# Sums of sorted rows in two PSUM banks, spread over each chunk's step, in a graph layer kernel

### What is the reference?

```python
h = relu(layernorm(x))                                  # 6250 nodes x 256, float32
env = 0.5 * (cos(d * pi / 10) + 1) * (d < 10)           # d: 100000 edge distances
r = exp(-0.5 * ((d[:, None] - centers) / (abs(widths) + 1e-5)) ** 2) * env[:, None]   # 64 wide
r = silu(r @ rbf_w1 + rbf_b1) @ rbf_w2 + rbf_b2         # 64 x 64, 64 x 64
W = silu(r @ filt_w1 + filt_b1)                         # 64 x 256
W = silu(W @ filt_w2 + filt_b2) @ filt_w3 + filt_b3     # 256 x 256, 256 x 256
msg = (h[dst] @ node_w + node_b) * W                    # a row of each edge
agg = segment_sum(msg, src, 6250)
y = layernorm(h + agg) * ln_g + ln_b
out = x + y * sigmoid(y @ gate_w + gate_b)
```

### What was edited?

Sums beside the chunks go through two banks (`cps` and `z1`, so four halves), tile by tile, and stand at several places of the step: two ahead of the first weights, two behind them, four behind layer 3; on VectorE one add stands between other operations at a time. Layer 1 now writes to `z2[0]`, which layer 2 uses too. Layer 2 of a chunk is cut in two: the first 128 columns in step t, the other 128 in step t+1, issued in turn with the first of the next chunk, whose operands lie in the other 64 partitions. Layer 3 is ordered by the halves of its input, and the products of the second pair of tiles move to step t+3. After the chunks, picks are made two quads ahead, and each half of four banks is used by itself. Group borders and quads shift a little (the last sums are 60 quads, not 64); the later counts are spread over steps 8 to 19, which are unrolled; and 49 clearing transfers at the start are issued by SyncE instead of GpSimd. SyncE's reloads of sorted rows are issued between its other loads in an iteration, not after them.

```diff
-ENDS = (23, 37, N_SUPER // 2)
+ENDS = (24, 38, N_SUPER // 2)
...
-QUADS = (112, 72, 64)
+QUADS = (112, 72, 60)
...
+UNROLLED = 5
+AHEAD = 8
...
+        sum_bank = [cps, z1]
...
-            for t in range(8):
+            for t in range(4 * UNROLLED):
...
+            sp.wait_ge(tab_v, 2)
+            sp.wait_ge(zero_fix, 16 * 8)
+            for b in range(NB):
+                first = sp.value_load(zero_a[0:1, b:b + 1], min_val=0, max_val=(N_TILES + 3 * NB - 1) * P)
+                sp.dma_start(by_node[bass.ds(first, P), :], zeros[:]).then_inc(zero_var, 16)
...
-            pool.wait_ge(tab_v, 2)
-            pool.wait_ge(zero_fix, 16 * 8)
-            for b in range(NB):
-                first = pool.value_load(zero_a[0:1, b:b + 1], min_val=0, max_val=(N_TILES + 3 * NB - 1) * P)
-                pool.dma_start(by_node[bass.ds(first, P), :], zeros[:]).then_inc(zero_var, 16)
...
                 act.wait_ge(z1_ready, s + 1)
-                wait_past(act, z2_ready, s * 4 - 4)
+                wait_past(act, z2b_ready, s * 2 - 2)
                 wait_past(act, lo1_ready, s)
-                act.activation(a1, z1[:], ACT.Silu, bias=b1_sb[:])
-                act.activation(a1_p[q][0][:], z1[:], ACT.Silu, bias=b1_sb[:]).then_inc(a1_ready, 1)
+                act.activation(a1, z2[0][:], ACT.Silu, bias=b1_sb[:])
...
             def step(t, n, k, ph_on=False):
                 if exists(t):
-                    for m in range(2):
-                        act.wait_ge(z2_ready, t * 2 + m + 1)
-                        if m == 0:
-                            wait_past(act, z3_ready, t * 2 - 2)
-                        wait_past(act, lo2_ready, t * 2 - 1 + m)
-                        act.activation(a2[m], z2[m][:], ACT.Silu, bias=b23_sb[:, m:m + 1])
-                        act.activation(a2_p[k % 2][0][:, m, :], z2[m][:], ACT.Silu, bias=b23_sb[:, m:m + 1]).then_inc(a2_ready, 1)
+                    act.wait_ge(z2a_ready, t + 1)
+                    wait_past(act, z3_ready, t * 2 - 2)
+                    wait_past(act, lo2a_ready, t)
+                    act.activation(a2[0], z2[0][:], ACT.Silu, bias=b23_sb[:, 0:1])
+                    act.activation(a2_p[k % 2][0][:, 0, :], z2[0][:], ACT.Silu, bias=b23_sb[:, 0:1]).then_inc(a2a_ready, 1)
+                if exists(t - 1):
+                    act.wait_ge(z2b_ready, t)
+                    wait_past(act, z3_ready, t * 2 - 4)
+                    wait_past(act, lo2b_ready, t - 1)
+                    act.activation(a2[1], z2[1][:], ACT.Silu, bias=b23_sb[:, 1:2])
+                    act.activation(a2_p[(k + 1) % 2][0][:, 1, :], z2[1][:], ACT.Silu, bias=b23_sb[:, 1:2]).then_inc(a2b_ready, 1)
...
-                nc.tensor.matmul(z1[:], w1_sb[:], r_in[q][:], start=True, stop=True).then_inc(z1_ready, 1)
-
-            def sums(q, slot, half, bank, free):
-
-                pe.wait_ge(pick_ready, q + 1)
-                pe.wait_ge(add_ready, free)
-                for e in range(2):
-                    i = nc.tensor.matmul(bank[:, e * HID:(e + 1) * HID], pick[slot][:, 2 * half + e, :],
-                                         ph[slot][:, 2 * half + e, 0:HID], start=True, stop=True)
-                i.then_inc(seg_ready, 1)
+                wait_past(pe, a2a_ready, s * 2)
+                nc.tensor.matmul(z2[0][:], w1_sb[:], r_in[q][:], start=True, stop=True).then_inc(z1_ready, 1)
+
+            def sums(tile, i, slot, bank, half, behind):
+
+                if i == 0:
+                    pe.wait_ge(pick_ready, tile[0] + 1)
+                pe.wait_ge(add_ready, tile[1] - i % 2 - behind + 2 + AHEAD)
+                nc.tensor.matmul(bank[:, half * HID:(half + 1) * HID], pick[slot][:, i, :], ph[slot][:, i, 0:HID],
+                                 start=True, stop=True).then_inc(seg_ready, 1)
...
-                def half(i):
+                def some_sums(which):
                     if ph_on:
-                        q = quad(n, 2 * k + i // 2)
-                        sums(q, (2 * k + i // 2) % RING, i % 2, cps, q * 4 + 2 * (i % 2) + 1)
-
+                        for i in which:
+                            q = quad(n, 2 * k + i // 4)
+                            sums((q, q * 4 + i % 4), i % 4, (2 * k + i // 4) % RING, sum_bank[i % 4 // 2], i % 2, 4)
+
+                if exists(t) and k % 2 == 0:
+                    pe.wait_ge(a1_ready, n * 2 + k // 2 + 1)
+                    pe.wait_ge(lo1_ready, n * 2 + k // 2 + 1)
                 if exists(t):
-                    h = k % 2
-                    part = slice(h * R, h * R + R)
-                    q = k // 2
-                    if h == 0:
-                        pe.wait_ge(a1_ready, n * 2 + q + 1)
-                        pe.wait_ge(lo1_ready, n * 2 + q + 1)
-                    for m in range(2):
-                        wait_past(pe, a2_ready, t * 2 - 1 + m)
-                        for term, (wi, ai) in enumerate(TERMS):
-                            i = nc.tensor.matmul(z2[m][:], w23_p[wi][part, m * P:(m + 1) * P], a1_p[q][ai][part, :],
+                    wait_past(pe, a2a_ready, t)
+                if exists(t - 1):
+                    wait_past(pe, a2b_ready, t - 1)
+                for term, (wi, ai) in enumerate(TERMS):
+                    for m, (c, kc, done) in enumerate(((t, k, z2a_ready), (t - 1, (k + 3) % 4, z2b_ready))):
+                        if exists(c):
+                            part = slice(kc % 2 * R, kc % 2 * R + R)
+                            i = nc.tensor.matmul(z2[m][:], w23_p[wi][part, m * P:(m + 1) * P], a1_p[kc // 2][ai][part, :],
                                                  start=term == 0, stop=term == 2)
-                        i.then_inc(z2_ready, 1)
-                half(0)
+                            if term == 2:
+                                i.then_inc(done, 1)
+                some_sums(range(0, 2))
+                c2 = k % 2
+
+                def weights_of(pair):
+                    if not exists(t - 2):
+                        return
+                    if pair == 0:
+                        pe.wait_ge(a3_ready, t * 2 - 2)
+                        pe.wait_ge(lo3_ready, t * 2 - 2)
+                    wait_past(pe, msg_ready, t * 2 - 5 + pair)
+                    for i2 in range(2):
+                        tile = pair * 2 + i2
+                        o = wps[pair][:, i2 * HID:(i2 + 1) * HID]
+                        nc.tensor.matmul(o, ones_bf[:], bias_parts[:, 0, :], start=True, stop=False)
+                        for kk in range(2):
+                            for term, (ai, wi) in enumerate(TERMS):
+                                i = nc.tensor.matmul(o, a3_p[c2][ai][:, kk, tile * P:(tile + 1) * P], f3_p[wi][:, kk, :],
+                                                     start=False, stop=kk + term == 3)
+                    i.then_inc(w_ready, 1)
+
+                weights_of(0)
+                some_sums(range(2, 4))
                 if k % 2 == 1:
...
                 if exists(t - 1):
                     c1 = (k + 1) % 2
-                    pe.wait_ge(a2_ready, t * 2)
-                    pe.wait_ge(lo2_ready, t * 2)
-                    for m in range(2):
-                        wait_past(pe, a3_ready, t * 2 - 3 + m)
-                        for kk in range(2):
+                    for kk, (hi, lo) in enumerate(((a2a_ready, lo2a_ready), (a2b_ready, lo2b_ready))):
+                        pe.wait_ge(hi, t)
+                        pe.wait_ge(lo, t)
+                        for m in range(2):
+                            if kk == 0:
+                                wait_past(pe, a3_ready, t * 2 - 3 + m)
                             for term, (wi, ai) in enumerate(TERMS):
                                 i = nc.tensor.matmul(z3[m][:], f2_p[wi][:, kk, m * P:(m + 1) * P], a2_p[c1][ai][:, kk, :],
                                                      start=kk + term == 0, stop=kk + term == 3)
-                        i.then_inc(z3_ready, 1)
-                half(1)
-                c2 = k % 2
-                for pair in range(2):
-                    if exists(t - 2):
-                        if pair == 0:
-                            pe.wait_ge(a3_ready, t * 2 - 2)
-                            pe.wait_ge(lo3_ready, t * 2 - 2)
-                        wait_past(pe, msg_ready, t * 2 - 5 + pair)
-                        for i2 in range(2):
-                            tile = pair * 2 + i2
-                            o = wps[pair][:, i2 * HID:(i2 + 1) * HID]
-                            nc.tensor.matmul(o, ones_bf[:], bias_parts[:, 0, :], start=True, stop=False)
-                            for kk in range(2):
-                                for term, (ai, wi) in enumerate(TERMS):
-                                    i = nc.tensor.matmul(o, a3_p[c2][ai][:, kk, tile * P:(tile + 1) * P], f3_p[wi][:, kk, :],
-                                                         start=False, stop=kk + term == 3)
-                        i.then_inc(w_ready, 1)
```

(192 more changed lines are left out.)

30 lines of the change are left out of this document (10 added, 20 removed).

### Where does the old version spend its time?

How to read it: one execution, slowest core, us unless ns; L and a number is a source line. 1 busy time by engine, 2 the same in 40 slices (tenths; PEclk the granted TensorE clock), 3 DMA queues, 4 the chain that set the end, 5 groups by cost and what they waited for, 6 DMA issues and landing times.

```text
span 3552.5 us, 52087 instructions
## 1 busy us (share of the span) xinstructions
PE 2620.7 (74%) x11926; PEld 1980.0 (56%) x11926; DVE 1967.2 (55%) x4839; ACT 1411.5 (40%) x2232; POOL 1680.2 (47%) x1628
## 2 busy tenths in 40 slices
PE   4759888888888878887778776777777775555556
PEld 3547666666666656665666555555555564333335
DVE  7377555555555556655565655555555553333358
ACT  3638666666666643344434333343333331000002
POOL 0366777777777775354444534434433543000000
PEclk9779999999999988998999998898888897555568
DMA  7545555555433344444443444334334433222213
GB/s 226 178 113 164 173 169 161 164 166 166 132 121 121 123 157 161 128 135 148 133 140 127 160 126 133 121 114 143 129 121 126 128 105 120 79 79 79 79 59 120
DMA packets 339042, 473.23 MB, mean 133 GB/s; under 512 B 68289, under 2 KB 261729, under 8 KB 338946
## 3 DMA queue, kind: packets, MB, share of 16 engines
q1 hardware_dynamic: 247602, 243.20, 23.0%
q0 software_dynamic: 77616, 215.46, 18.3%
q10 hardware_dynamic: 13728, 13.67, 1.2%
HBM read 304.68 MB, written 167.47 MB: 133 GB/s over the span
## 4 chain that ended last, share of the span: by engine, by line
POOL 20%; issue 19%; PE 18%; DVE 16%; DVEq 15%; DMA 4%; SPq 1%; POOLq 1%; ACT 0%; ACTq 0%
DVEq L1116 12%; POOL by_node L564 11%; POOL work L552 10%; PE cps L797 6%; DMA x_sb<-by_node 4%; DVE agg L1119 3%; DVE pick_all L1108 3%; PE z3a L833 3%; DVE a_p L1132 2%; PE z3b L833 2%; PE z2a L797 2%; PE z L790 2%; PE z3a L797 2%; DVEq L1119 1%; DVE seen L1089 1%
## 5 line engine op out<-in xcount | busy, mean ns | idle before, releaser
L552 POOL DMA_INDIRECT work<-hn_tab,dst_c x784 | 815.6, 1040 | 714.8 <-DMA dst_c<-dst_cols 463.0
L564 POOL DMA_INDIRECT by_node<-work,target x784 | 836.3, 1067 | 451.0 <-issue 436.8
L797 PE MATMUL cps<-x_sb,pick_all 128*128 128x256 f32 x1472 | 458.8, 439 | 395.0 <-DVE agg L1119 210.7
L1119 DVE TENSOR_TENSOR agg<-agg,cps 128x256 f32 x736 | 309.1, 420 | 639.0 <-PE cps L797 377.3
L797 PEld LDWEIGHTS cps<-x_sb,pick_all 128*128 128x128 f32 x1472 | 277.2, 207 | 516.2 <-DVE agg L1119 374.8
L1132 DVE TENSOR_TENSOR a_p<-stage,a_p 128x512 fp32r<-128x512 f32 x784 | 507.9, 686 | 54.5 <-ACT a_p L678 28.4
L677 ACT ACTIVATE stage<-z2a,b_sb 128x512 f32<-128x512 f32 x196 | 134.4, 686 | 808.5 <-PE z2a L817 777.1
L833 PE MATMUL z3a<-a_p,f_p 128*128 128x512 f32 x1176 | 447.5, 526 | 0.0
L850 PE MATMUL wb<-f_p,a_p 128*128 128x256 f32 x2352 | 363.1, 302 | 0.0
L850 PE MATMUL wa<-f_p,a_p 128*128 128x256 f32 x2352 | 360.6, 300 | 0.0
L833 PEld LDWEIGHTS z3a<-a_p,f_p 128*128 128x128 f32 x1176 | 275.3, 239 | 144.2 <-issue 83.9
(11 more groups left out here) (173 smaller groups left out, 3724.4 us busy)
## 6 DMA issues: line engine op xcount, KB each, us to landing
x_sb<-by_node SPq DMA_DIRECT2D x248, 528.0 KB, 3.9
work<-dist SPq DMA_DIRECT2D x196, 128.0 KB
work<-env_d SPq DMA_DIRECT2D x196, 128.0 KB
by_node<-zeros SPq DMA_DIRECT2D x16, 1056.0 KB, 6.9
by_node<-zeros SPq DMA_DIRECT2D x98, 132.0 KB
x_sb<-x SPq DMA_DIRECT2D x20, 640.0 KB, 5.2
work<-hn_tab,dst_c POOLq DMA_INDIRECT x784
by_node<-work,target POOLq DMA_INDIRECT x784, 2.5
```

What stands on the lines that cost most here:

```text
L552: pool.indirect_dma_start(out=hn_g[q][j // 2][:, (j % 2) * HID:(j % 2 + 1) * HID], out_offset=None, in_=hn_tab, in_offset=bass.IndirectOff ...
L564: pool.indirect_dma_start(out=by_node, out_offset=bass.IndirectOffsetOnAxis(ap=target[q][:, j:j + 1], axis=0), in_=mrow[q][:, j, :], in_of ...
L797: i = nc.tensor.matmul(bank[:, e * HID:(e + 1) * HID], pick[slot][:, 2 * half + e, :], ph[slot][:, 2 * half + e, 0:HID], start=True, stop= ...
L1119: V.tensor_tensor(node, node, bank[:, e * HID:(e + 1) * HID], ALU.add).then_inc(add_ready, 1)
```

### How fast was the old version?

| | kernel before |
|---|---|
| time, median of 3 | 3559.93 us |
| the profiled execution's own time | 3554.14 us |
| its span in the profile | 3552.5 us |
| TensorE busy | 2620.7 us (74%) |
| VectorE busy | 1967.2 us (55%) |
| GpSimd busy | 1680.2 us (47%) |
| ScalarE busy | 1411.5 us (40%) |
| granted TensorE clock, mean | 0.853 of full speed |
| sums beside the chunks, first and last start | 1296.6 and 2963.1 us |
| sums after the chunks, first and last start | 2995.6 and 3429.9 us |

### What did the forecast say?

It took waits to bound the stage with sums and serial picks the last sums; 240 us there, 171 in the last sums and some 20 at the start gave together 430 us less, about 3130 us, range 3010 to 3290.

### What happened to the run time?

Change in run time: -15.6%.

The changed kernel took 3007.12 us, median of 4 runs (2998.82 to 3008.9), against 3559.05 us before: a ratio of 0.8444, 95% interval 0.8427 to 0.8461. Its profiled execution took 3008.9 us, with a span of 3006.4 us.

What follows compares the result with a forecast made beforehand.

Steps and rivals of the forecast that it cites:

- the last sums: Sums after the chunks: picks two quads ahead and half banks leave VectorE the pace, 4.6 us a quad, 171 us less.
- a cycle of waits: Sums beside the chunks: waits between engines are the limit; TensorE idles 243 of 1000 us ahead of sums, mostly removable.
- a floor of 14.3 us a chunk: Sums beside the chunks: VectorE's 10.5 us of work plus about 0.48 us of gap ahead of each add remain.
- leftover waits: Sums beside the chunks: waits that remain bring a chunk to 15.8 us, for 240 us less over 92 chunks.
- 13.9 us of TensorE's own: Sums beside the chunks: TensorE's busy time per chunk that remains, 18.4 x 302/400.
- VectorE as what binds: Sums beside the chunks: after the change VectorE's work and gaps, 14.3 us a chunk, bind.
- the paired layer 2: Sums beside the chunks: issuing layer 2 in pairs adds little, since VectorE binds; no separate size given.
- The start: Start of the kernel: spreading the counts and moving the clearing gives some 20 us.
- The stage without sums: Chunks before the sums: GpSimd, busy 311 of 400 us, sets the pace and keeps it.
- The way to be slower: Before the sums: layers 1 and 3 wait for same-step SiLUs, 4 us a chunk for 104 chunks; 3805 us, chance 0.04.

### Why was the prediction right in direction and outside its range by 3 us?

**The main cause.** The change takes 546 us off the span: 336 in the stage where sums run beside the chunks (18.10 to 14.45 us a chunk) and 192 in the sums after them (6.79 to 4.03 us a quad, and 60 quads for 64). Beside the chunks it takes the second bank and the new places together: with one bank and the new places the stage took 2018.8 us, with two banks and the old places 1597.2, with both 1329.1. In the kernel before, with neither and without the other parts of the change, it took 1664.8. After the chunks the picks made ahead are the largest part, 117.6 us.

**Not separated beside the chunks.** The 3.65 us a chunk are not only waits. TensorE waits 4.5 us a chunk ahead of sums before and 2.3 after (243.4 us for 54 chunks, 157.1 for 68), and its own busy time went from 13.9 us a chunk (302 of 400 us busy at 18.4 us a chunk) to 12.3 (337 of 400 at 14.6), with a shorter layer 2 and a granted clock of 0.94 of full speed against 0.89 in those windows. How much of the gain is the clock, and how much the shorter layer 2, was not tested. Two more parts of the diff were not taken back alone. An add's address is now loaded ahead of the wait for its sums, not after it, so an add that waits begins about 0.7 us sooner (0.96 to 0.21 us behind its sums after the chunks); with 136 such waits in 54 chunks before, that is at most 1.8 us a chunk, an estimate. And before the change VectorE waited 41.9 us in 1000 for reloaded rows ahead of its picks, now not at all; SyncE's loads stand in another order. Two banks at the old places keep both parts and take only 68 us off the stage, so there they do not bring the gain by themselves.

**Right: what was on the path.** The forecast read the stage as a cycle of waits, no engine full, and the last sums as a chain of pick, matmul and adds. Both hold. TensorE's wait ahead of sums fell from 243 us in 1000 to 157, none of it for a pick, and with picks made late again, all else as changed, the last sums went from 241.9 us back to 359.5.

**Wrong: what would be left of the stage.** This is the step that failed. The forecast put a floor of 14.3 us a chunk under the stage, VectorE's 10.5 busy us and eight gaps of 0.48 us ahead of adds, and 1.5 us of leftover waits, so 15.8 us a chunk and 240 us in all; it was 14.45 us and 336 us. There is no such floor. The 0.48 us is no fixed price of an add: in the 0.90 us from one add's start to the next the trace shows VectorE's sequencer loading the next add's address (0.30 and 0.19 us) and then issuing, and about half of that comes after the add ahead has ended. Other work can fill it: with something else between them the gap fell to 0.21 us ((58.3 + 59.9) us over 547 adds), and four adds of eight put back behind another add cost 18.9 us of the whole stage. With the finding of scatter places moved behind the last add the stage came down to 12.88 us a chunk, well below the floor, with the same work on VectorE. The forecast's other sum, 13.9 us of TensorE's own, was no floor either: it took TensorE's busy time as unchanged, and that was 12.3 us after the change.

**Wrong: VectorE as what binds.** The pace after the change is a loop through three engines: TensorE's layer 2 and, in every second step, layer 1, ScalarE's SiLU, VectorE's work up to the fourth add, which frees the second bank, and TensorE's last two sums and weights. Of VectorE's work it was what stands ahead of that add that counted. 0.93 us a chunk taken away behind it moved the stage by 3.7 us of 1329; 3.2 us in every second step moved from ahead of it to the end took 143.8 us off, 3.13 us for each of 46 pairs of steps. The change had itself put those 3.2 us there.

**Open: the paired layer 2.** The forecast gave it little, since VectorE would bind; VectorE did not. The six matmuls did get shorter, from 1.67 us to 0.90, but in the timeline the first half, which the SiLU waits for, is ready about 0.95 us after the start in both. Issued three and three they ran in pairs all the same, so no run here has TensorE's time at this place doubled or halved, and its worth stays open.

**Mis-sized a little: the last sums.** Forecast 171 us, measured 192.5. A quad before was put at 6.98 us, read from one, and was 6.79 in the mean. A quad after was put at four adds of 0.90 us, a pick of 0.68 and a gap, 4.6 us, and was 4.03: the pick falls into a gap between two adds, which is there anyway. Of the 192.5 us the picks made ahead are 117.6, with the higher clock that came with them; four quads fewer, at 6.79 us each, are 27. The rest, 48 us or 0.8 us a quad, is almost all the address load: with the picks late again the first add of a quad began 0.21 us behind the end of its sums, before the change 0.96. The forecast did not have this part.

**Right: the ends.** The start was put at 20 us and gave 19.3; which of the parts there gave it was not tested. The stage without sums kept its pace (GpSimd 308.88 us busy of 400 us, against 310.62). TensorE was the busier engine there, 334 us, and is so with 319; that its shorter time hardly moved the pace (294 and 300 operations of GpSimd in the 400 us) speaks for GpSimd as what sets it. The way to be slower, layer 1 and layer 3 waiting on SiLUs of the same step, did not show there.

### What carries over to other kernels?

A gap ahead of an instruction is not part of its engine's time until it is seen to stay when something else stands there: sum busy time for a floor, and look for the loop above it; and a busy sum holds only for the clock and the order of work in which it was read. An address that an engine loads for an instruction belongs ahead of that instruction's wait. When a shared buffer is doubled, ask next which instruction frees the second one, and what the engine that frees it does first; here work moved behind it was worth nearly its length (3.13 of 3.2 us), and work saved behind it nothing (0.04 of 0.93 us). A second buffer and the places of its users are one change: here two banks at the old places took 68 us off a stage, one bank at the new places put 354 us on, and both took 336 off.

### What did the runs show of the hardware that was not expected?

Two groups of matmuls whose operands lie in different halves of the 128 partitions ran at the same time though one was issued wholly ahead of the other: three and three, issued in blocks, started 0.01 us apart pair by pair, and the six took 0.90 us where six in one half took 1.67 us (2309.33 to 2311.00 us in the timeline of the kernel before). The Trainium skill, TensorEngine Tiling (Array Packing), Key Properties, says that different tiles can execute weight loads and matmuls in parallel, and these traces agree. The Trainium skill, TensorE: Matmul & The Clock Gate, in the part on packing small matmuls, says that matmuls start and end strictly in the order of issue; the run with three and three shows the fourth in the kernel's order starting 0.01 us after the first, so here the measurement decides.

The granted clock in the last sums rose from a mean of 0.58 (3000 to 3432 us before) to 0.83 (2646 to 2887 us after) as TensorE's waits between quads became shorter, and with the picks late again it was 0.69 (2648 to 3007 us). In that stage the four matmuls of two sums take 2.07 us in some places and 1.13 us in others, near the ratio of its two levels, 1.2 and 2.4 GHz. Before the change, behind waits of 3.32, 3.20 and 3.39 us for the pick, they took 2.07, 2.07 and 1.50 us (from 3201.81, 3208.79 and 3215.95 us on). A part of the gain in the last sums may be the clock, and it was not separated.

VectorE's sequencer takes part of an add's time: the load of a place in `agg` took 0.30 us (median of 992 loads before the change) and a register step behind it 0.19. Two adds in a row begin 0.90 us apart at 0.42 us of work each, and where other instructions stand between them the gap ahead of an add falls from 0.48 to 0.21 us.
